# A new order of stages in the loop of the later layers: fc0 first, query features and feed-forward statistics moved

### What is the reference?

```python
x = x + ln(softmax_attention(ln(x), rot, ent))       # 16 heads of 16
x = x + ln(token_mix_ffn(ln(x), W_r, W_k, W_v, mu_r, mu_k))
x = x + ln(linear_attention_block(ln(x), wq, wk, wv, w1, b1, w2, b2, g1, be1, g2, be2))
x = x + ln(silu_ffn(ln(x), w_gate, w_up, w_down))    # 768 hidden, integer weights

# token_mix_ffn: xr, xk mix each token with the one before it
out = sigmoid(xr @ W_r.T) * (square(relu(xk @ W_k.T)) @ W_v.T)
# linear_attention_block: the features are Q = elu(q) + 1, K = elu(k) + 1
KV = einsum('nshd,nshv->nhdv', K, v / L)
Z = 1 / (einsum('nlhd,nhd->nlh', Q, K.sum(1)) + 1e-6)
x = x + einsum('nlhd,nhdv,nlh->nlhv', Q, KV, Z) * L
x = x + (gelu(layernorm(x, g2, be2) @ w1.T + b1) @ w2.T + b2)
# silu_ffn
out = (silu(x @ wg.T) * (x @ wu.T)) @ wd.T
```

### What was edited?

Three order lists change, for PE, ACT and DVE, in the "all" phase alone; the stages themselves and all their waits stay. On PE fc0, the first half of the GELU network's projection w1, stands ahead of mix, the transposes of the normalized input n; mix goes between fc0 and fc1, and q behind down2. On ACT fc0 likewise stands first, and the key exponential k ahead of the copy yT. On DVE the feed-forward statistics ffn stand first, n4 behind out, and q_low ahead of in2, which writes n.

```diff
 PE_ORDER = {
-    "all": "mix fc0 uT fc1 mix_k mix_r nT val up0 up1 proj0 up2 up3 proj1 msg proj2 up4 up5 proj3 v k down0 yT down1 q down2 kv down3".split(),
+    "all": "fc0 mix fc1 uT mix_k mix_r nT val up0 up1 proj0 up2 up3 proj1 msg proj2 up4 up5 proj3 v k down0 yT down1 down2 q kv down3".split(),
 ACT_ORDER = {
-    "all": "mix fc0 uT fc1 mix_k mix_r nT keep up0 up1 high0 high1 up2 up3 high2 high3 up4 up5 high4 high5 v yT k q keep_x1".split(),
+    "all": "fc0 mix fc1 uT mix_k mix_r nT keep up0 up1 high0 high1 up2 up3 high2 high3 up4 up5 high4 high5 v k yT q keep_x1".split(),
 DVE_ORDER = {
-    "all": "x4 b2 mix ffn n4 out in0 n4_low f up0 up1 low0 low1 x2 up2 up3 low2 low3 msg n2 up4 up5 low4 low5 u y k_low o k_feat in1 in2 q_low q_feat kv diag".split(),
+    "all": "ffn x4 b2 mix out n4 in0 n4_low f up0 up1 low0 low1 x2 up2 up3 low2 low3 msg n2 up4 up5 low4 low5 u y k_low o k_feat in1 q_low in2 q_feat kv diag".split(),
```

### What did one profiled run look like?

How to read it: one execution, slowest core, us unless ns; L and a number is a source line. 1 busy time by engine, 2 the same in 40 slices (tenths; PEclk the granted TensorE clock), 3 DMA queues, 4 the chain that set the end, 5 groups by cost and what they waited for, 6 DMA issues and landing times. The chain is left out here.

```text
span 3330.6 us, 48007 instructions
## 1 busy us (share of the span) xinstructions
PE 2954.9 (89%) x18048; PEld 1183.9 (36%) x18048; DVE 1500.7 (45%) x3558; ACT 2328.0 (70%) x2581; POOL 218.3 (7%) x196
## 2 busy tenths in 40 slices
PE   0898998999999999999999996488899999999986
PEld 0121221222222222222222221356666666666654
DVE  6231220332431442431331111667778888866674
ACT  0999999999999998999999997123333333333332
POOL 0000000000000000000000000111111111110110
PEclk9999999999999999999999998789999999999998
DMA  4310111310210310210111101111122211111010
GB/s 123 110 53 27 59 44 34 98 37 33 88 40 27 112 47 27 73 58 31 61 48 39 34 29 53 51 51 51 51 67 67 62 57 57 44 45 57 25 45 20
DMA packets 124726, 177.84 MB, mean 53 GB/s; under 512 B 41936, under 2 KB 99536, under 8 KB 124240
## 3 DMA queue, kind: packets, MB, share of 16 engines
q1 hardware_dynamic: 124496, 174.76, 16.4%
HBM read 107.62 MB, written 67.11 MB: 52 GB/s over the span
## 5 line engine op out<-in xcount | busy, mean ns | idle before, releaser
L617 ACT ACTIVATE probs<-ps 128x1024 f32<-128x1024 f32 x2048 | 1896.2, 1183 | 57.4 <-PE ps L401 55.9
L524 PE MATMUL ps<-probs,vals 128*32 128x512 f32 x8192 | 1099.6, 609 | 27.8 <-issue 27.8
L401 PE MATMUL ps<-qT,kT 64*128 64x512 f16 x4096 | 732.3, 387 | 95.6 <-DMA kT<-split_dram 27.3
L401 PEld LDWEIGHTS ps<-qT,kT 64*128 64x128 f16 x4096 | 172.5, 93 | 1143.1 <-ACT probs L617 1020.4
L524 PEld LDWEIGHTS ps<-probs,vals 128*32 128x32 f32 x8192 | 162.1, 108 | 323.5 <-issue 261.1
L762 DVE COPY sums<-ps 128x512 f32<-128x512 f32 x64 | 44.2, 691 | 515.9 <-PE ps L524 515.9
L1181 PE MATMUL layers_ps<-yT,weight_mem 128*128 128x512 f32 x512 | 240.0, 623 | 2.4 <-ACT hT L1420 2.4
L1187 PE MATMUL layers_ps<-weight_mem,hT 128*128 128x256 f32 x1024 | 231.5, 380 | 0.0
L1447 ACT ACTIVATE gate<-layers_ps 128x512 f32<-128x512 f32 x96 | 57.3, 597 | 225.1 <-PE layers_ps L1335 225.1
L1187 PEld LDWEIGHTS layers_ps<-weight_mem,hT 128*128 128x128 f32 x1024 | 193.0, 190 | 29.8
L1335 PE MATMUL layers_ps<-n4T,weight_mem 128*128 128x512 f16 x768 | 176.8, 384 | 6.8 <-DVE n4T L1670 6.8
(11 more groups left out here) (223 smaller groups left out, 2670.8 us busy)
## 6 DMA issues: line engine op xcount, KB each, us to landing
split_dram<-parts SPq DMA_DIRECT2D x28, 768.0 KB, 3.7
qT<-split_dram SPq DMA_DIRECT2D x128, 128.0 KB
kT<-split_dram SPq DMA_DIRECT2D x128, 128.0 KB
xs<-in_x_dram SPq DMA_DIRECT2D x4, 2048.0 KB, 11.3
qT<-split_dram SPq DMA_DIRECT2D x128, 64.0 KB
kT<-split_dram SPq DMA_DIRECT2D x128, 64.0 KB
heads_dram<-result SPq DMA_DIRECT2D x64, 128.0 KB, 7.5
q_in<-q_dram SPq DMA_DIRECT2D x16, 512.0 KB, 3.3
```

What stands on the lines that cost most here:

```text
L401: last = nc.tensor.matmul(SCORES[slot][:, n * BANK:(n + 1) * BANK], kT[buf][rows, j * P:(j + 1) * P], qT[buf][rows, q0:q0 + BANK], start=T ...
L524: mm = nc.tensor.matmul(ACC[32 * c:32 * c + 32, :], vals[buf][:, j, :], probs[:, j % PROBS, c * BANK:(c + 1) * BANK], start=(j == 0), stop ...
L617: nc.scalar.activation(probs[:, j % PROBS, half * T // 2:(half + 1) * T // 2], SCORES[slot_of(at)], ACT.Exp, scale=OPERAND_SCALE ** -2).th ...
```

### How long did it take before?

| | before |
|---|---|
| time, median of 3 | 3334.83 us |
| profiled execution, its time / its span | 3332.36 / 3330.6 us |
| busy over the span: PE / DVE / ACT | 2954.9 / 1500.7 / 2328.0 us |
| stretch 2655.30 to 2734.90 us (one iteration, 79.60 us), busy: PE / DVE / ACT | 73.20 / 64.44 / 28.70 us |
| granted TensorE clock: whole run / that iteration | 0.968 / 0.95 of full speed |

### What was predicted before the run?

VectorE's stretch from key minimum to mixing was taken to bound eight iterations, saving 42 us; two early ones, bound by TensorE, about 7 each. Together some 55 us, to 3280 us, range 3266 to 3298.

### Did it help?

New time over old: 0.9851, so faster.

The changed kernel takes 3284.61 us (median of 4 runs, 3283.04 to 3286.14) beside 3334.69 us before (4 runs): 50.1 us less, ratio 0.9851 with a 95% interval of 0.9839 to 0.9863. The profiled execution's span falls from 3330.6 to 3284.4 us.

What follows compares the result with a forecast made beforehand.

Steps and rivals of the forecast that it cites:

- first step: At an iteration's head, TensorE runs fc0 while VectorE finishes the query features, using its idle time; no arithmetic is added.
- this hole: TensorE's idle time before an iteration's opening transposes, waiting for query features: 64.8 us in ten waits, 6.36 us in one iteration.
- the strongest way to a slower kernel: Late query exponential stalls fc0's GELUs on ScalarE, TensorE's idle time stays, statistics delay mixing ten times: 3356 us; slower 0.03.
- Then VectorE decides: VectorE's stretch from key minimum to mixing sets the iteration: 3.4 us of waits go, mixed operands ready some 30 us after.
- TensorE will wait 1 to 2 us at mix_k: TensorE waits 1 to 2 us for the mixed operands; ScalarE's order may hold fc0's third piece about 1 us.
- An iteration gets about 5.2 us shorter: Per iteration with feed-forward statistics, mix_k's start comes about 5.2 us sooner after the key minimum; eight give 42 us.
- The statistics ahead of the mixing add 2.1 us: On VectorE, feed-forward statistics now precede the mixing and lengthen the stretch by 2.1 us: 1.42 and small operations behind.
- Two early iterations: Two iterations without feed-forward statistics, taken as bound by TensorE alone, should give about 7 us each.
- Together 55 us, to 3280 us: Whole kernel: eight iterations' 42 us plus two early ones at about 7 each, some 55 us, giving 3280 us.

### Why was the prediction right in its sum, and what its first step does not carry?

The main cause of the 50.1 us: VectorE reaches the query features, for which TensorE waits at the head of an iteration, 3.5 us sooner (14.1 instead of 17.6 us after the key minimum). Three waits of 1.07, 1.19 and 1.12 us are gone: ScalarE's key exponential comes earlier, and the query minimum and the normalization fill the other two. Those moves alone (query minimum ahead of the normalized input, projections q behind down2, key exponential ahead of the yT copy) took the kernel from 3333.3 to 3294.7 us, 38.6 of the 50 us. fc0 at the iteration's head brings about 10 us on top of them. In the kernel before, mix_k, the first product of the mixed operands, started 35.2 us after the key minimum: 17.6 us of VectorE up to the features, and behind them 17.4 us of TensorE's transposes, fc0, uT and fc1 (2655.31 to 2672.67). With fc0 ahead of the features, TensorE is through before the mixing, which then decides, at 29.8 us.

- *"The change fills this hole": fc0 runs while VectorE finishes the features.* In the changed kernel this came true, but it is the smaller part of the gain and does not stand by itself: with fc0 moved alone the kernel took 3328.0 us, 5.8 us less. fc0's third piece needs a PSUM bank that a GELU reads, and the GELU stood behind a late query exponential in ScalarE's order; TensorE waited 4.42 us there. What the prediction told as the strongest way to a slower kernel, GELUs held up behind a late query exponential, is what happens when fc0 moves without the features, though that kernel was still not slower.
- *Then VectorE decides: the mixed operands are ready 30 us after the key minimum.* Right: 29.8 us. This sum carried the forecast, and it holds the features' moves already. That VectorE decides was shown from both sides. Freeing TensorE of 7.9 us of waits for the GELUs (copy of x1 ahead of the query exponential) gave no gain, 3288.8 us. Taking 2 us out of VectorE's mixing (GpSimd's addition of b2 moved away) gave another 24 to 25 us, 3259.5 us.
- *TensorE will wait 1 to 2 us at mix_k, and about 1 us for fc0's third piece.* Right: 1.94 us and 1.00 us in the iteration shown.
- *An iteration gets about 5.2 us shorter, eight give 42 us.* Right: eight iterations went from 640.4 to 597.7 us, 42.7 us. The composition was not foreseen: 30.9 us are idle time, 11.8 us are shorter matmuls. Behind the hole of 6.4 us the granted clock was 0.50, that is 1.2 GHz, and eight transposes took 1.96 us; after the change they take 1.04 us at the head. The Trainium skill, "TensorE: Matmul & The Clock Gate", Part 1, says that the clock is not a boost: it is throttled by default and activity releases it. These rows agree. The idle time that is left still costs some clock in some iterations: mix_k behind 1.94 us of waiting took 5.39 us in one (0.57 granted over its first 3.3 us), and behind 1.93 us it took 3.69 us in the next (1.00).
- *The statistics ahead of the mixing add 2.1 us.* They do lengthen the stretch, but this was no price of the order. With the statistics put back the kernel took 3284.1 us, no less: TensorE then waited 2.1 us at the sigmoid's projections, eight times, for the banks that the output's normalization frees. The prediction looked only at the mixed operands and not at this second debt.
- *Two early iterations, bound by TensorE alone, give about 7 us each.* The size came out, 8.4 and 7.6 us (70.5 to 62.0 and 70.4 to 62.7 us from one mix_r to the next). The reason given does not hold: TensorE was busy for 46.0 and 57.1 us of these two.
- *Together 55 us, to 3280 us.* The time was 3284.6 us, inside the range of 3266 to 3298. At the tenth mix_r after 2170 us the changed kernel was 55.3 us ahead in the profiled executions (2916.23 against 2860.95), though it had come to the early iterations 3.5 us later. The 9.1 us lost behind that point were not foreseen; they leave 46.2 us between the two spans. 2.7 us of them lie in the last iterations of the changed list, where the transposes nT now wait 1.42 us for the copy of uT. 6.4 us lie in the unchanged "drain" iterations, at a granted clock of 0.93 instead of 0.97. The loss goes with fc0's place: behind the tenth mix_r the three kernels with mix first took 412.8 to 414.9 us, the five with fc0 first 416.2 to 423.5 us, the least of these with b2 moved. Why the clock falls in the drain was not tested and stays open.

Not separated by a run: which of the three moves around the features brings how much. Their waits, 1.07, 1.19 and 1.12 us, are of like size.

### What carries over to other kernels?

When an engine stands idle for another's result, ask what makes that result late before looking for work to fill the hole: shortening the late engine's stretch brought 38.6 us, the filling alone 5.8 us, because the filler had a dependence of its own on the same late engine; on top of the shorter stretch it brought about 10 us. In a loop of in-order engines, follow the late engine from one handover to the next and list everything that it owes (here the features, the mixed operands, the freed banks); an order that pays one debt sooner may pay another later, and moving work between them then gives nothing. Where the trace shows the same operation at two durations, look at what ran beside it.

### What did the runs show of the hardware?

VectorE's first two products of the mixing took 3.38 us while GpSimd added b2 (2626.72 to 2630.10 in the changed kernel), and 1.41 us when the addition was moved away (2616.61 to 2618.02). GpSimd's rows in these two kernels:

```profile
2626.32 2.56 POOL L1163 TENSOR_TENSOR o<-x,row_mem 128x1024 f32<-128x1024 f32 x1
```

```profile
2627.25 2.36 POOL L1163 TENSOR_TENSOR o<-x,row_mem 128x1024 f32<-128x1024 f32 x1
```

With fc0 moved alone the addition (2655.60 to 2657.95) met the scaling ahead of the products instead, which reads one tensor, and it was the scaling that grew, from 0.88 to 2.27 us, while the products stayed at 1.41 us:

```profile
2656.37 2.27 DVE L1539 TENSOR_SCALAR xk<-n1T,one_minus_mu 128x512 f32<-128x512 f32 x2 [1.82 <-ACT n1T L1377]
...
2659.46 1.41 DVE L1543 SCALAR_TENSOR_TENSOR xk<-n1T,weight_mem,xk 128x512 f32<-128x512 f32 x2
```

In these meetings VectorE's operation paid most. The addition took 2.35 us with fc0 moved alone and 2.36 us when it was moved away, where it started while VectorE stood idle, and 2.56 us in the changed kernel, where it started during a scaling. Not every operation pays: with the addition moved away, its last 0.9 us ran beside an operation that reads one operand from PSUM and one from SBUF, which took 1.23 us, as in the changed kernel without the addition beside it:

```profile
2628.68 1.23 DVE L1670 SCALAR_TENSOR_TENSOR n4T<-layers_ps,n4T 128x1024 f16<-128x1024 f32 x1 [2.49 <-ACT n4T L1428]
```

The Trainium skill, "GPSIMD Engine Reference", section "Key points", says that GpSimd shares its SBUF interfaces with VectorE and contends with instructions that have two SBUF inputs or run in a 2-port mode. The products with their two inputs agree; that the scaling ran in such a mode no row here shows.
